# Another order of the weight preparation while a decoder layer's pipeline fills

## The edit

Calls that prepare weights are moved to other places in the lists of the four engines; the weight halves, means and centred pieces are the same. In the first stages of tiles 0 and 1:

```diff
--- before.py
+++ after.py
@@ -654,6 +654,7 @@
                 pool.tensor_tensor(shift_row[n][:, :], neg_mean[n][:, :], rstd[n][:, :], ALU.mult).then_inc(dev[n], 1)
                 if n == 0 and first(b, 1):
                     centre(5)
+                    centre(6)
 
             def head_deviation(s, n):
 
@@ -683,8 +684,6 @@
                 last.then_inc(dk_r, 1)
                 if first(b, 0):
                     centre(4)
-                if first(b, 1):
-                    centre(6)
 
             def gate_silu(s):
                 b, par, half = s
@@ -701,8 +700,6 @@
                 b, par, half = s
                 after(pool, kv_ev, b, nth=1, per=2)
                 after(pool, kdca_in, b, nth=16, per=16)
-                if first(b, 0):
-                    pool.wait_ge(cent, 2 * (KC + len(POOL_CENTRED) + 1))
                 pool.tensor_tensor(kraw[:, :], kraw[:, :], bkv_sb[:, 0:D], ALU.add).then_inc(kb_r, 1)
 
             def v_bias(s):
@@ -891,6 +888,8 @@
                 act.activation(kg1[:, :], a1[:, 0:L], ACT.Identity, scale=UN, bias=kg_one[:, :]).then_inc(kg1_r, 1)
                 if first(s[0], 0):
                     split_hi(1)
+                if first(s[0], 1):
+                    split_hi(6)
 
             def log_sigmoid(s):
                 b, par, half = s
@@ -902,21 +901,19 @@
                 act.activation(zl[:, :], zl[:, :], ACT.Ln, bias=1.0).then_inc(lsig, 1)
                 if first(b, 0):
                     split_hi(2)
+                if first(b, 1):
+                    second_out()
+                    split_hi(7)
 
             def q_decay(s):
                 after(act, sums, s[0], nth=3, per=3)
                 act.activation(eq[:, :], dq[:, :], ACT.Exp, scale=1.0 / NORM).then_inc(eq_r, 1)
-                if first(s[0], 1):
-                    second_out()
 
             def k_decay(s):
                 after(act, dk_r, s[0])
                 act.activation(dk[:, :, :], dk[:, :, :], ACT.Exp, scale=1.0 / NORM).then_inc(dke_r, 1)
                 if first(s[0], 0):
                     split_hi(3)
-                if first(s[0], 1):
-                    split_hi(6)
-                    split_hi(7)
 
             def v_out(s):
                 b, par, half = s
@@ -931,8 +928,6 @@
                 act.activation(ge[:, :], ge[:, :], ACT.Ln, bias=1.0).then_inc(ge_r, 1)
                 after(act, ge_r, b, nth=2, per=3)
                 act.activation(ge[:, :], ge[:, :], ACT.Exp, scale=-1.0).then_inc(ge_r, 1)
-                if first(b, 0):
-                    split_hi(5)
 
             def ramp_hi(s):
                 if first(s[0], 0):
@@ -949,6 +944,8 @@
             def o_out(s):
                 after(act, oT_ps, s[0])
                 take(oT[:, :, :], cols(b0), 1.0, oT_r)
+                if first(s[0], 0):
+                    split_hi(5)
 
             def o_square(s):
                 square(od[:, :], b1, o_ps, s[0], hq[0])
@@ -1252,13 +1249,13 @@
                 for c in range(2):
                     last = nc.tensor.matmul(a0[:, c * L:(c + 1) * L], wkg2_sb[:, c * P:(c + 1) * P], kg1[:, :], start=True, stop=True)
                 last.then_inc(kg2_ps, 1)
+                if first(b, 1):
+                    second_kv()
 
             def a1_v(s):
                 b, par, half = s
                 weights(b, 0)
                 rows(a1, xth, xtl, C_V, v_ps)
-                if first(b, 1):
-                    second_kv()
 
             def a1_g(s, ks):
                 b, par, half = s
@@ -1724,12 +1721,14 @@
             def second_low():
                 dve.wait_ge(dca_split, 1)
                 low(dca_l, dca32, XS, dca_h).then_inc(dca_split, 1)
+                split_low(4)
 
             def weights_cross():
+                split_low(7)
                 dve.wait_ge(consts_b_in, 16 * len(consts_b))
                 n = KC + len(POOL_CENTRED)
-                centre_heads(heads(bkv_sb[:, 0:D]), cent_sums[:, 1, :], n + 1)
-                centre_heads(heads(bq_sb[:, :]), cent_sums[0:BROW, 0, :], n + 2)
+                centre_heads(heads(bq_sb[:, :]), cent_sums[0:BROW, 0, :], n + 1)
+                centre_heads(heads(bkv_sb[:, 0:D]), cent_sums[:, 1, :], n + 2)
                 dve.wait_ge(cent, 2 * n + 4)
                 dve.memset(row_w[:, :], WS / (BROW // 2))
                 dve.tensor_scalar(bq16[:, :], bq_sb[:, :], XS, None, ALU.mult).then_inc(bq_r, 1)
@@ -1769,8 +1768,6 @@
                     for n in x_loaded(b):
                         dve.wait_ge(x_in[n], 16)
                 row_stats(0, x_all[:, seq(b)], b)
-                if first(b, 1):
-                    second_low()
                 if first(b, 0):
                     centre_first()
 
@@ -1779,8 +1776,6 @@
                 low(xtl[:, :, :], cols(a0), XS, xth[:, :, :]).then_inc(xtl_r, 1)
                 if first(s[0], 0):
                     split_low(0)
-                if first(s[0], 1):
-                    means(5)
 
             def a1_weights(s):
                 if first(s[0], 0):
@@ -1800,8 +1795,6 @@
                 if first(b, 0):
                     split_low(2)
                     means(4)
-                if first(b, 1):
-                    means(6)
 
             def a1_decayed(s):
                 b, par, half = s
@@ -1818,12 +1811,15 @@
                     last = dve.scalar_tensor_tensor(kt[par][:, :, w], k3[:, :, 0:KTW[i]], GLA_SCALE * UN, dk[:, :, w],
                                                     ALU.mult, ALU.mult)
                 last.then_inc(qk_r, 1)
-                if first(b, 1):
-                    split_low(6)
+                if first(b, 0):
+                    split_low(3)
 
             def a1_gate(s):
                 after(dve, g_ps, s[0])
                 dve.scalar_tensor_tensor(gf[:, :], a1, UN, bg_sb[:, :], ALU.mult, ALU.add).then_inc(gf_r, 1)
+                if first(s[0], 0):
+                    means(5)
+                    means(6)
 
             def a1_gate_floor(s):
                 after(dve, gf_r, s[0], nth=1, per=2)
@@ -1836,15 +1832,19 @@
                 src, lo, n = {D0_MASK: (d0, 1536, 2), A0_MASK: (a0, 1024, 2), MASKS: (psum[1][:, :], 0, 4)}[part]
                 mask = causal[:, :, :].bitcast(I32).rearrange("p e t -> p (e t)").unsqueeze(1).to_broadcast([P, n, 2 * L])
                 dve.copy_predicated(groups(scm[:, lo:lo + n * 2 * L]), mask, groups(src)).then_inc(scm_r, 1)
+                if part == MASKS and first(s[0], 0):
+                    second_low()
 
             def a2_norm(s):
                 head_norm(s, 0, od, b1, on_r)
+                if first(s[0], 0):
+                    split_low(6)
 
             def a2_low(s):
                 after(dve, oth_r, s[0])
                 low(otl[:, :, :], cols(b0), XS, oth[:, :, :]).then_inc(otl_r, 1)
                 if first(s[0], 0):
-                    split_low(5)
+                    weights_cross()
 
             def a2_residual(s):
                 b, par, half = s
@@ -1855,18 +1855,13 @@
                 b, par, half = s
                 wait_apart(x1_r, b + 1)
                 row_stats(1, x_all[:, seq(b)], b)
-                if first(b, 0):
-                    weights_cross()
 
             def b1_ctx(s):
                 b, par, half = s
                 after(dve, cth_r, b)
                 low(ctl[:, :, :], ctx32[par][:, :, :], XS, cth[:, :, :]).then_inc(ctl_r, 1)
                 if first(b, 0):
-                    split_low(3)
-                    split_low(4)
-                if first(b, 1):
-                    split_low(7)
+                    split_low(5)
 
             def b1_k_norm(s):
                 head_norm(s, 1, kraw, kraw[:, :], kn_r)
```

## What the kernel has to compute

```python
# x: (16, 128, 512), ctx_1024: (16, 128, 256), all float32
x = x + gated_linear_attention(layernorm(x))            # 16 heads, decay per key channel, head norm, silu gate
x = x + cross_attention(layernorm(x), ctx_1024)         # q, k normalized per head; 112 keys and 16 dca keys
x = x + mixture_of_experts(layernorm(x))                # 4 experts, top 2, capacity 512 tokens, exact gelu

# cross attention
kv_dca = (y_dca @ Wkv_dca + bkv_dca).reshape(b, DCA, 2, H, HD)
k_dca = _ln(kv_dca[:, :, 0], kn_dca_w, kn_dca_b)
q = _ln((x @ Wq + bq).reshape(b, s1, H, HD), qn_w, qn_b)
kv = jnp.concatenate([y_main @ Wk + bk, y_main @ Wv + bv], axis=-1)
ctx = _attn(qT, k, v) + _attn(qT, k_dca, v_dca)
return ctx @ Wo + bo
```

## The kernel as it stood

| | |
|---|---|
| median of three runs | 983.99 us (978.83, 983.99, 984.73) |
| profiled execution | 978.83 us, its span 977.1 us |
| TensorE busy | 884.2 us (90%) |
| VectorE busy | 674.8 us (69%) |
| ScalarE busy | 448.8 us (46%) |
| GpSimd busy | 486.0 us (50%) |
| mean granted TensorE clock | 0.97 |

### Its profile

How to read it: one execution, slowest core, us unless ns; L and a number is a source line. 1 busy time by engine, 2 the same in 40 slices (tenths; PEclk the granted TensorE clock), 3 DMA queues, 4 the chain that set the end, 5 groups by cost and what they waited for, 6 DMA issues and landing times.

```text
span 977.1 us, 19481 instructions
## 1 busy us (share of the span) xinstructions
PE 884.2 (90%) x7496; PEld 506.5 (52%) x7496; DVE 674.8 (69%) x1305; ACT 448.8 (46%) x748; POOL 486.0 (50%) x558
## 2 busy tenths in 40 slices
PE   1788999999999999999999864899999999999995
PEld 1455656666666666666665632444434444444442
DVE  6887788878888788887877657565544454445952
ACT  3645665566656666566656631222322332233210
POOL 1677887778877787778854201010720010005823
PEclk9999999999999999999999985899999999999998
DMA  7614000000000000000031062223452253236682
GB/s 273 184 55 138 4 19 18 20 18 3 18 15 18 14 7 18 15 18 3 18 122 45 2 230 75 105 87 96 121 164 96 88 172 129 86 119 208 186 262 87
DMA packets 42415, 81.90 MB, mean 84 GB/s; under 512 B 11778, under 2 KB 12098, under 8 KB 42370
## 3 DMA queue, kind: packets, MB, share of 16 engines
q1 hardware_dynamic: 37378, 66.58, 20.7%
q0 software_dynamic: 4992, 14.70, 5.3%
HBM read 67.62 MB, written 13.65 MB: 83 GB/s over the span
## 4 chain that ended last, share of the span: by engine, by line
PE 51%; POOL 24%; DVE 11%; issue 7%; ACT 2%; DMA 1%; another core or an unknown queue 1%; POOLq 1%; SPq 0%; DVEq 0%; ACTq 0%
PE ps L1184 15%; PE ps L1186 15%; PE ps L1185 15%; POOL hrs L664 10%; POOL pr L724 4%; PE ps L1190 3%; POOL rstd L652 2%; PE ps L1356 1%; POOL kraw L706 1%; POOL dk L680 1%; POOL pr L726 1%; POOL od L698 1%; PE ps L1571 1%; DMA big<-x_scratch,token_of 1%
## 5 line engine op out<-in xcount | busy, mean ns | idle before, releaser
L1157 ACT ACTIVATE big<-ps 128x512 f32<-128x512 f32 x64 | 38.2, 597 | 234.0 <-PE ps L1186 213.4
L664 POOL TENSOR_TENSOR hrs<-hve,neg_half 128x16 f32<-128x16 f32 x43 | 133.5, 3104 | 3.4
L2193 DVE TENSOR_SCALAR big<-big 128x512 f16<-128x512 f32 x64 | 27.9, 435 | 119.2 <-ACT big L1157 111.3
L1184 PE MATMUL ps<-w2h,big 128*128 128x512 f16 x256 | 97.5, 381 | 3.1 <-DVE big L1689 3.1
L1186 PE MATMUL ps<-w2h,big 128*128 128x512 f16 x256 | 97.7, 382 | 0.0
L1184 PE MATMUL ps<-big,w1h 128*128 128x512 f16 x256 | 97.3, 380 | 0.4 <-DVE big L1689 0.4
L1185 PE MATMUL ps<-w2l,big 128*128 128x512 f16 x256 | 97.5, 381 | 0.0
L1185 PE MATMUL ps<-big,w1h 128*128 128x512 f16 x256 | 97.1, 379 | 0.0
L1186 PE MATMUL ps<-big,w1l 128*128 128x512 f16 x256 | 97.0, 379 | 0.0
L803 POOL DMA_INDIRECT big<-x_scratch,token_of x16 | 18.2, 1139 | 148.5 <-PE ps L1190 81.5
L820 POOL DMA_INDIRECT y_fetched<-y_scratch,idx_get x32 | 38.7, 1210 | 96.8 <-DMA y_scratch<-big 87.4
(11 more groups left out here) (342 smaller groups left out, 2350.3 us busy)
## 6 DMA issues: line engine op xcount, KB each, us to landing
wst<-in_w SPq DMA_DIRECT2D x28, 1024.0 KB
x_scratch<-xn SPq DMA_DIRECT2D x16, 256.0 KB, 2.1
y_fetched<-in_w SPq DMA_DIRECT2D x4, 1024.0 KB, 14.1
out<-x_all SPq DMA_DIRECT2D x4, 1024.0 KB
pr<-in_w_attn SPq DMA_DIRECT2D x3, 1024.0 KB, 9.2
x_all<-in_w_attn SPq DMA_DIRECT2D x3, 1024.0 KB, 11.4
x_all<-in_x SPq DMA_DIRECT2D x1, 3072.0 KB, 11.6
y_scratch<-big SPq DMA_DIRECT2D x12, 256.0 KB
```

The lines of the kernel that those rows point to most:

```text
L664: pool.tensor_tensor(hrs[n][:, :], hve[n][:, :], neg_half[:, :], ALU.pow).then_inc(hdev[n], 1)
L1157: act.activation(hg[f % 2], psum[f % 2][:, 512:1024], ACT.Gelu, scale=UN).then_inc(hg_r, 1)
L1184: nc.tensor.matmul(o, lh, rh, start=first, stop=False)
```

## Forecast, written ahead of the run

VectorE, in program order, was taken to set the pace of the fill from 33 to about 70 us, with TensorE waiting. +12 to +12.5 us at tile 0's residual and -4 to -4.3 behind it gave about +8: 991.5 us, range 983 to 999.

## Timing with the edit

Run time went up by 0.56%.

| | before | after |
|---|---|---|
| median of 20 runs | 982.10 us (974.79 to 985.27) | 986.81 us (984.26 to 992.25) |
| ratio | 1 | 1.0056 (95% interval 1.0042 to 1.0070), that is +5.5 us (4.1 to 6.9); the two medians lie 4.7 us apart |
| profiled execution's span | 977.1 us | 980.9 us |
| tile 0's residual of the first attention | 58.47 us | 73.50 us |
| the same of tile 1 ("the mark" below) | 93.91 us | 104.04 us |

The kernel is slower by about half a per cent. By the two traces it loses 10.1 us before tile 1's residual, still has 10.0 of them at tile 15's, and of these about 6 us are missing at the end. Three rows of the kernel before, for comparison: the residuals of tiles 0 and 1, and GpSimd's product with tile 0's gate.

A forecast was written before the change was run, and what follows sets the result against it.

The forecast's parts named there:

- The step of VectorE's order: VectorE after tile 0's decayed products (32.8 us): preparation, statistics, masks and gate until 46.5 us, only then tile 1's low half.
- The term from the square to the residual: Tile 0, square at about 53 us, then root, norm, gating, output projection: residual from 58.47 to about 71, +12 to +12.5.
- What is given back behind the residual: VectorE behind tile 0's residual: bias work and piece 6's low half gone, query projection's low half near 77, -4 to -4.3.
- the low half of piece 7, gone from the next step: VectorE's next step: its removal frees VectorE only where it waited for TensorE anyway, worth nothing.
- That the fill's loss reaches the end: Steps after the fill run the same instructions as before, so whatever the fill gains or loses reaches the end.
- The size at the end: Whole kernel: about +8 us, 991.5 us; 0.57 for within 1%, 0.36 for slower by over 1%.
- The rival: In the fill, means and centring overlap matrix products better, first cross product starts 6 us earlier and sets pace: about 979 us.

## Looking back

### Why the prediction was right, and where it was off

The change moves the preparation of weights (means, centring, high and low halves) to earlier places in the engines' instruction lists, while the pipeline of tiles fills. A tile's own steps there are: VectorE's low half of the activations, the square of the attention output on ScalarE, its variance and their inverse root per head on GpSimd, the product with the gate (whose sigmoid is ScalarE's), the output projection on TensorE and the residual on VectorE. Piece 4 is the weights of the dca keys and values, 5 of the context's, 6 of the cross query, 7 of the cross output; the dca product is TensorE's product of the dca context with piece 4. The prediction was +8 us, to 991.5 us (983 to 999), with 0.57 for a change within 1%. Measured were +5.5 us (ratio 1.0056, interval 1.0042 to 1.0070), 986.81 us.

**The main cause.** Preparation, piece 6's above all, now stands ahead of tile 0's own steps and of tile 1's low half: its means ahead of tile 1's low half on VectorE, its centring (4.25 us) ahead of tile 0's root on GpSimd, its high half (1.91 us) ahead of tile 0's square on ScalarE. All three engines and TensorE wait on one another through it, so the square starts at 52.5 and not at 40.8 us, and TensorE stands still twice for 5.9 us. Moving the means of pieces 5 and 6 and the centring of 6 alone made the kernel before 5.0 us slower (3.0 to 7.0), with tile 1's first residual at 102.4 us; with pieces 6 and 7 put back in the kernel after it came at 98.6 us instead of 104.0, and the ratio to before fell from 1.0056 to 1.0025. ScalarE's order alone undone gave as much within the noise (ratio 1.0021, 1.0000 to 1.0042; tile 1's first residual at 99.2), so these costs overlap and can't be added. The rest, about 2.5 us by the ratio with pieces 6 and 7 back (0.7 to 4.3), belongs to the other moves: there tile 1's low half still starts at 43.3 us and not at 38.2, behind the low halves of pieces 3 (the output weights) and 4 and the means of 5, and the high half of piece 5 stands ahead of the square, which starts at 47.8. The runs don't divide it further.

**The step of VectorE's order: right.** It had tile 1's low half ready to start at 46.5 us, and it started at 46.19; the square was put at about 53 and came at 52.5.

**The term from the square to the residual: too small.** It had +12 to +12.5 us at tile 0's residual and 15.0 were measured. The step took the chain through the root. But the gated output waited for the gate: the copies of the dca product and the high half of piece 7 stand ahead of the gate's sigmoid on ScalarE, which ended at 60.6 us, 1.5 us behind the root. The product with the gate then took 2.45 us and not 1.27, with the low half of piece 6, which the change puts there, running beside it on VectorE. So the gated output came 14.1 us later (64.8 us and not 50.7). Of that 1.9 us are hidden, because before it had waited for TensorE, which was in the dca product: TensorE took it up 12.25 us later, which is the term as forecast, by another path. From there to the residual it was 8.7 us and not 5.9, and these 2.8 us the prediction put at nothing. 2.5 of them are TensorE's clock, at its lower level from 62.9 to 69.7 us: the transposition took 0.9 us where it takes 0.4 at the higher level, and the query and key product of 48 small multiplications 4.7 where it takes 2.7. With the copies and the high halves of pieces 6 and 7 put behind the sigmoid, tile 1's first residual came 4.8 us earlier, at 99.2. The clock was at its lower level from 39 to 52.7 us too, beginning behind a wait of 3.0 us and lasting through the first of 5.9. The Trainium skill says in "TensorE: Matmul & The Clock Gate", Part 1, that the default state is throttled and activity releases the throttle; the trace agrees: both low stretches began with TensorE waiting or just behind a wait, and ended with it at work.

**What is given back behind the residual: right in size, though not as worked out.** 4 to 4.3 us were forecast, and the low half for the query projection came 11.1 us later than before where tile 0's residual came 15.0 later: 3.9. But the bias work (4 us) and the low half of piece 6 (2.3) that no longer stand there are 6.3 us together, and the prediction gave no reason for counting less; in the trace 2.4 us of it became a wait of VectorE for the high half of the same activations on ScalarE. It was also right that the low half of piece 7, gone from the next step, is worth nothing: VectorE waited 2.80 us for TensorE in its place, and 0.85 before.

**That the fill's loss reaches the end: right as far as tile 15's residual.** From tile 1's first residual to there both kernels take 431.3 to 431.4 us. Behind it, 11 us of idle reductions put in at tile 3 cost 12.4 us in all (7.2 to 17.7), which speaks for the same; but the change itself shows less at the end than there.

**The size at the end: too large by 2.5 us, for reasons only partly found.** The fill's loss was 10.1 us in the first pair of traces, more than the 8 forecast, and yet the times differ by 5.5. Part is that the first trace of before had a short fill. Its dca product stands behind a wait of about 3 us, in or just behind which the clock fell in some runs and not in others: in three profiles of the same instructions up to there the wait was 2.87, 3.19 and 3.54 us, the dca product took 5.2, 6.9 and 7.9, and tile 1's first residual stood at 93.9, 96.4 and 98.1 us, and filling the wait with ten idle products made the kernel 1.8 us faster (0.4 to 3.1). In the kernel after it stood at 104.0 and 104.6. That makes 8.2 us on average; by the gain of 1.8 us, put wholly on the fill, before's usual place would be 94.7 (92.9 with the wait filled, and 1.8; 93.3 to 96.0) and the loss 9.6, an estimate. The remaining 3 to 4 us must lie behind tile 15's residual, where the instructions are the same: that part took 451.8 and 453.0 us in the traces of before (453.4 with the delay at tile 3), 445.6 and 446.9 in those of after, and 447.9 to 455.6 in the other kernels. Half of that spread is the clock again: in the four traces that show it low for some 13 us between 545 and 565 us, the way from tile 15's residual to the first gelu is 104.6 to 104.9 us, in the others 99.4 to 101.0. Whether after meets this less often, or by chance in two profiles, stays open. In all, the first pair of profiled executions lie 3.8 us apart and the medians 4.7, so the totals of the traces don't settle it.

The second profile of before, and below it that of the kernel after, in that stretch:

```profile
540.00:552.00 12.00, 9.97 (x108) 8.34 (x102) 5.49 (x9) 6.93 (x14) 1.36 (x2) 0.73 0.00 1
```

```profile
540.00:552.00 12.00, 9.69 (x89) 6.50 (x89) 8.14 (x14) 8.74 (x22) 7.46 (x8) 1.00 0.07 23
```

That the total came within the forecast's range therefore owes something to luck: the fill lost as much as forecast or up to 2 us more, by terms of which one was 2.5 to 3 us too small, and the end showed 3 to 4 us less than the fill had lost.

**The rival: wrong.** It had the dca product start 6 us earlier and set the pace. Its operands were ready at 41.7 us, but in TensorE's list it stands behind the decay's second product, which needs tile 1's low half: it started at 49.1 us, 1.7 us later than before.

### What to carry to other kernels

Work that nothing needs soon must not stand ahead of a pipeline's own step in any engine's list: in order, about 4 us of means on VectorE and 4.3 us of centring on GpSimd, itself busy for only half of the span, cost alone 5.0 us (3.0 to 7.0), about as much as the whole change, because the tile's own root and low half stood behind them and the other engines waited for those. The costs of such moves in several engines overlap, so judge them by the chain and not by their sum: undone on ScalarE alone the change's loss at tile 1's first residual fell by 4.8 us, on ScalarE and in part on VectorE by 4.3, for pieces 6 and 7 in all engines by 5.5, and each time something else that the change had moved held tile 0: tile 1's later low half in the first, GpSimd's centring ahead of the root in the second (by 3.4 us), the high half of piece 5 ahead of the square in the last. And compare landmarks of several traces of each kernel before a difference of some us is put on the change: the same kernel's fill differed by 4 us between profiles.

### What the runs showed of the hardware

- Behind a wait of TensorE of about 3 us its granted clock fell in some runs (waits of 3.54 and 3.19 us; 0.50 to 0.52 from 47 to 53 us in the kernel with a delay put in only later) and not in another (2.87 us; 1.00), with the same instructions. Of the 24 products behind it 14, 9 and none ran slowed, and they took 7.9, 6.9 and 5.2 us. The Trainium skill says of the count of slow products after a kernel's start, in "TensorE: Matmul & The Clock Gate", Part 1: "And it's run-variable"; these traces show the like in the middle of a kernel.
- GpSimd's elementwise work is slowed by VectorE's weight splits, and not by VectorE's being busy. In the first 140 us of all traces the inverse root of 128x16 took 4.83 to 4.85 us wherever a 128x2048 split (staged weights and high half in, both in SBUF) ran beside it for 2.1 us, and 2.91 to 3.25 elsewhere, also with VectorE busy for 2.3 us with copies and reductions. Centring four blocks took 6.12 us beside such a split and 4.25 without, the gate's product 1.27 without, 2.45 beside 1.3 us of one and 3.23 beside 2.1 us, in the second profile of after. Where a split began only in the last 0.6 us of the gate's product, that product kept its 1.27 us, the split took 2.76 us and not 2.3, and GpSimd's next product 3.12 and not 1.46. The Trainium skill's "GPSIMD Engine Reference", section 1 (Specifications), has the SBUF interfaces shared with VectorE, with contention where VectorE's instructions have two SBUF inputs; the traces agree.
